# A 2048-node graph network on one core: weight splits moved between two stages, a reordered loop in the first

### What does this kernel compute?

```python
h = relu(layernorm(x));  x = x + gat(h, adj, ...)        # first stage: norm, projection, attention logits
h = relu(layernorm(x));  x = x + diffusion(h, adj, ...)  # X = h, S = adj, two steps, here the first
    Q = Xa @ W1;  K = Xa @ W3
    A = top_p_softmax(Q @ W2 @ K.T, 0.9)                 # per row: keep the largest until 0.9 is reached
    Xf = R @ Xf;  Xa = A @ Xa                            # R = (S + I) / row sums
    Z = Z + (Xf @ U1s[s] + Xa @ U2s[s])
h = relu(layernorm(x));  x = x + two_sided(h, adj)
h = relu(layernorm(x));  x = x + adj @ (h @ weight) + bias
# x: 2048 x 512, adj: 2048 x 2048, float32
```

### What does the change do?

In `project` the first chunk of x is loaded ahead of the weight; the shift of tile t is formed at the end of turn t of VectorE's loop, where it was formed in turn t + 1 behind the measuring of tile t + 1. U2's loads and splits go from `diffuse_first` to `queries`, the low halves behind its last tile. The queries of the first two tiles are copied there from SBUF to SBUF into the ring that `diffuse_first` reads, so that its first two loads from DRAM and TensorE's wait for them are gone. Some buffers move.

```diff
--- before.py
+++ after.py
@@ -273,8 +273,9 @@
             with nc.allow_non_contiguous_dma(reason="attention columns"):
                 for which, source in enumerate((a1, a2)):
                     sp.dma_start(a_cols[:, which, :], columns(source)).then_inc(a_in, 16)
+            load_x(0)
             sp.dma_start(w_sb, weight.rearrange("(k p) n -> p k n", p=P)).then_inc(w_in, 16)
-            for c in range(4):
+            for c in range(1, 4):
                 load_x(c)
             for t in range(NT):
                 wait(sp, adj_cast, t - 3)
@@ -335,15 +336,14 @@
                 dve.tensor_scalar(d_col[:, t, :], ps_d[:, (t % 2) * 2 * H + H:(t % 2 + 1) * 2 * H], 0.0, None,
                                   ALU.add).then_inc(d_kept, 1)
 
+            measure(0)
             place_heads()
-            measure(0)
+            shift(0)
             measure(1)
-            shift(0)
+            shift(1)
             for t in range(2, NT + 4):
                 if t < NT:
                     measure(t)
-                if t - 1 < NT:
-                    shift(t - 1)
                 if t - 2 < NT:
                     keep_turned(t - 2)
                 if t == 2:
@@ -352,6 +352,8 @@
                     keep_both(t - 3)
                 if t >= 4:
                     keep_d(t - 4)
+                if t < NT:
+                    shift(t)
 
             dve.wait_ge(d_kept, NT)
             dve.tensor_reduce(top[:, 0, :], d_col.rearrange("p t h -> p h t"), AXIS.X, ALU.max).then_inc(top_found, 1)
@@ -822,17 +824,21 @@
             chain.link(dve.scalar_tensor_tensor(step[:, 5, :], step[:, 3, :], -0.5, step[:, 4, :], ALU.mult, ALU.mult))
 
 
-def queries(nc, m, t_w1, t_w2, t_w3, q_rows):
+def queries(nc, m, t_w1, t_w2, t_w3, u_keep, u_next, q_rows):
 
     h = m.f32(64, NT, D)
     parts = m.f16(96, NT, 2, D)
     keys, query = m.f32(128, HALF), m.f32(136, N, parts=64)
     h_t, w1_t, w2_sb, ring = m.f32(144, 2, KT, P), m.f32(156, D, parts=64), m.f32(148, 64, parts=64), m.f32(150, 2, D)
-    degrees = m.f32(160, 3, NT)
+    degrees = m.f32(149, 3, NT)
+    u_half, u_in_sb = [m.f16(168, KT, 2, D), m.f16(176, KT, 2, D)], [m.f32(160, KT, D), m.f32(184, KT, D)]
+    q_ring = m.f32(198, 2, P)
     step = m.norm
     with ExitStack() as ctx:
         def sem(name):
             return ctx.enter_context(nc.semaphore("D_" + name))
+
+        u_in, u_high, q_placed = [sem(f"u_in{k}") for k in range(2)], sem("u_high"), sem("q_placed")
 
         w_in, merged, merged_kept = sem("w_in"), sem("merged"), sem("merged_kept")
         ring_done, h_done, high_done, low_done = sem("ring_done"), sem("h_done"), sem("high_done"), sem("low_done")
@@ -846,9 +852,16 @@
             sp.dma_start(w1_t, t_w1).then_inc(w_in, 16)
             sp.dma_start(w2_sb, t_w2).then_inc(w_in, 16)
             sp.dma_start(m.qk_weight[:, :, 64:P], t_w3.rearrange("(k p) n -> p k n", p=P)).then_inc(w_in, 16)
+            for k, source in enumerate((u_keep, u_next)):
+                sp.dma_start(u_in_sb[k], source.rearrange("(k p) n -> p k n", p=P)).then_inc(u_in[k], 16)
+            for t in range(2):
+                sp.wait_ge(qk_kept, 2 * t + 1)
+                for part in (0, 64):
+                    sp.dma_start(q_ring[part:part + 64, t, :], query[:, tile_rows(t)]).then_inc(q_placed, 16)
             sp.wait_ge(qk_kept, 2 * NT)
             sp.dma_start(q_rows.rearrange("(t p) f -> p t f", p=P)[0:64, :, 0:P], query.rearrange("p (t n) -> p t n", n=P)).then_inc(q_stored, 16)
             sp.wait_ge(q_stored, 16)
+            sp.wait_ge(q_placed, 64)
 
         @block.scalar
         def _(act):
@@ -861,6 +874,9 @@
                 act.activation(ring[:, lane, :], h[:, t, :], ACT.Relu, scale=scale, bias=shift).then_inc(ring_done, 1)
                 act.activation(parts[:, t, 0, :], h[:, t, :], ACT.Relu, scale=scale, bias=shift).then_inc(high_done, 1)
             walk(act, tile, 2)
+            for k in range(2):
+                act.wait_ge(u_in[k], 16)
+                act.activation(u_half[k][:, :, 0, :], u_in_sb[k], ACT.Copy, scale=U_SCALE).then_inc(u_high, 1)
 
         @block.gpsimd
         def _(pool):
@@ -907,6 +923,10 @@
             for t in range(NT):
                 tile(t, t % 2, t // 2)
             keep(NT - 1)
+            for k in range(2):
+                dve.wait_ge(u_high, k + 1)
+                dve.scalar_tensor_tensor(u_half[k][:, :, 1, :], u_in_sb[k], U_SCALE, u_half[k][:, :, 0, :],
+                                         ALU.mult, ALU.subtract)
 
         @block.tensor
         def _(pe):
@@ -1048,7 +1068,7 @@
         chain.link(dve.tensor_tensor(s_above, s_above, base, ALU.add))
 
 
-def diffuse_first(nc, m, u_keep, u_next, q_in, q_out, v_rows, xf_rows, y_out):
+def diffuse_first(nc, m, q_in, q_out, v_rows, xf_rows, y_out):
 
 
     x = m.f32(64, NT, D)
@@ -1057,7 +1077,7 @@
     e_of, z = [m.f32(136, N), m.f32(144, N)], m.f32(152, N)
     cand_of, spare, junk_c = [m.f32(160, WINDOW), m.f32(161, WINDOW)], m.f32(162, WINDOW), m.f32(163, WINDOW)
     v, v_half = m.f32(164, D), m.f16(166, 2, D)
-    u_half, u_in_sb = [m.f16(168, KT, 2, D), m.f16(176, KT, 2, D)], [m.f32(152, KT, D), m.f32(144, KT, D)]
+    u_half = [m.f16(168, KT, 2, D), m.f16(176, KT, 2, D)]
     x_t_half = m.f16(188, 2, D)
     at = m.f16(184, 2, 2, 4 * P)
     x_t, xa, xs, y = m.f32(190, D), m.f32(192, D), m.f32(194, D), m.f32(196, D)
@@ -1086,7 +1106,6 @@
         def sem(name):
             return ctx.enter_context(nc.semaphore("E_" + name))
 
-        u_in, u_high, u_low = [sem(f"u_in{k}") for k in range(2)], sem("u_high"), sem("u_low")
         x_t_high, x_t_low = sem("x_t_high"), sem("x_t_low")
         ready, q_landed = sem("ready"), [sem(f"q_landed{k}") for k in range(2)]
         logits, picked, maxed, exp_done, cand_done, consts = (sem("logits"), sem("picked"), sem("maxed"), sem("exp_done"),
@@ -1109,11 +1128,6 @@
         def _(sp):
             def turn(p, lane, group):
                 if isinstance(p, int) and p == -1:
-                    for t in range(2):
-                        for part in (0, 64):
-                            sp.dma_start(q_ring[part:part + 64, t, :], queries_of(q_in, t)).then_inc(q_landed[t], 16)
-                    for k, source in enumerate((u_keep, u_next)):
-                        sp.dma_start(u_in_sb[k], source.rearrange("(k p) n -> p k n", p=P)).then_inc(u_in[k], 16)
                     return
                 if exists(p, 2) and exists(p, 0):
                     sp.wait_ge(logits, p * 4 + 4)
@@ -1230,10 +1244,6 @@
                     dve.wait_ge(ready, 1)
                     pick(0, 0)
                     pick(1, 1)
-                    for k in range(2):
-                        dve.wait_ge(u_high, k + 1)
-                        dve.scalar_tensor_tensor(u_half[k][:, :, 1, :], u_in_sb[k], U_SCALE, u_half[k][:, :, 0, :],
-                                                 ALU.mult, ALU.subtract).then_inc(u_low, 1)
                 elif exists(p, 0):
                     refine(p, lane)
                 else:
@@ -1246,10 +1256,6 @@
         def _(act):
             act.activation(xs[:, 0:1], m.minus_half[:, :], ACT.Exp)
 
-            for k in range(2):
-                act.wait_ge(u_in[k], 16)
-                act.activation(u_half[k][:, :, 0, :], u_in_sb[k], ACT.Copy, scale=U_SCALE).then_inc(u_high, 1)
-
             def keep_high(p, g):
                 act.wait_ge(turned, (p - 1) * 4 + (g + 1))
                 wait(act, product, (p - 1) * 4 + (g - 1))
@@ -1259,8 +1265,6 @@
                 if exists(p, 1):
                     act.wait_ge(maxed, p + 2)
                     wait(act, cut_done, p)
-                    if isinstance(p, int) and p == 0:
-                        act.wait_ge(u_low, 2)
                     act.activation(e_of[1 - lane], ps_logits, ACT.Exp, bias=of(1 - lane, NEG_MAX),
                                    accum_out=of(1 - lane, TOTAL)).then_inc(exp_done, 1)
                     act.activation(cand_of[1 - lane], cand_of[1 - lane], ACT.Exp, bias=of(1 - lane, NEG_MAX)).then_inc(cand_done, 1)
@@ -1323,7 +1327,7 @@
         @block.tensor
         def _(pe):
             def make_logits(t, lane, loads):
-                pe.wait_ge(q_landed[lane], loads * 32)
+                wait(pe, q_landed[lane], loads * 32)
                 wait(pe, exp_done, t)
                 for c in range(2):
                     for half in range(2):
@@ -1334,8 +1338,8 @@
 
             def turn(p, lane, group):
                 if isinstance(p, int) and p == -1:
-                    make_logits(0, 0, 1)
-                    make_logits(1, 1, 1)
+                    make_logits(0, 0, 0)
+                    make_logits(1, 1, 0)
                     return
 
                 def turn_a(g):
@@ -1398,7 +1402,7 @@
                     multiply(2)
                     multiply(3)
                 if exists(p, 2):
-                    make_logits(p + 2, lane, group + 2)
```

(5 more changed lines are left out.)

### Where does the old version spend its time?

The page is one execution under the profiler, slowest core; times in us unless marked ns, Lnnn a source line. Parts: engine busy times, 40 slices in busy tenths (PEclk is TensorE's granted clock), DMA queues, the critical chain, the costliest instruction groups (busy, mean ns, idle before and its releaser), DMA issues. The chain is left out here.

```text
span 2322.5 us, 29904 instructions
## 1 busy us (share of the span) xinstructions
PE 1969.0 (85%) x9067; PEld 873.7 (38%) x9067; DVE 1470.3 (63%) x4333; ACT 1121.6 (48%) x1299; POOL 341.8 (15%) x526
## 2 busy tenths in 40 slices
PE   5799999997555799999997388888888949999999
PEld 3432222222223344444443144443443424444444
DVE  3228999994456767766661698888888847122311
ACT  2467777772114233333333888888888625211100
POOL 1001111110631011111111001001010036000210
PEclk6699999998877899999998699999999979999999
DMA  4340101003661000000002300000000046020001
GB/s 181 138 149 0 37 0 37 1 0 106 267 229 49 13 30 26 31 31 31 31 29 105 109 11 21 21 11 21 10 21 19 10 159 221 0 95 0 0 32 41
DMA packets 59746, 135.03 MB, mean 58 GB/s; under 512 B 7720, under 2 KB 14760, under 8 KB 55528
## 3 DMA queue, kind: packets, MB, share of 16 engines
q1 hardware_dynamic: 59088, 131.64, 16.1%
q10 hardware_dynamic: 544, 2.16, 0.3%
HBM read 94.92 MB, written 38.86 MB: 58 GB/s over the span
## 5 line engine op out<-in xcount | busy, mean ns | idle before, releaser
L601 DVE SCALAR_TENSOR_TENSOR arena<-arena,scratch 128x1024 f32<-128x1024 f32 x256 | 312.9, 1285 | 69.1 <-ACT arena L578 69.1
L578 ACT ACTIVATE arena<-arena,scratch 128x1024 f32<-128x1024 f32 x256 | 273.0, 1138 | 84.1 <-PE banks L650 84.1
L644 PE MATMUL banks<-arena,scratch 128*64 128x512 f32 x1024 | 240.1, 608 | 19.4 <-DVE arena L601 12.6
L1354 PE MATMUL banks<-arena 128*128 128x512 f16 x768 | 177.2, 385 | 22.2 <-DVE arena L1177 22.2
L1768 PE MATMUL banks<-arena 128*128 128x512 f16 x768 | 175.0, 379 | 5.9 <-DVE arena L1545 5.8
L1688 ACT ACTIVATE scratch<-arena 128x2048 int8<-128x2048 f32 x80 | 159.9, 1999 | 32.5 <-DVE arena L1562 30.1
L1694 ACT ACTIVATE scratch<-arena 128x2048 int8<-128x2048 f32 x80 | 159.9, 1998 | 1.6
L644 PEld LDWEIGHTS banks<-arena,scratch 128*64 128x64 f32 x1024 | 68.7, 138 | 188.2 <-issue 127.5
L1805 PE MATMUL banks<-arena 128*128 128x512 f16 x512 | 114.9, 383 | 10.2 <-ACT arena L1714 10.2
L650 PE MATMUL banks<-arena,ones 128*32 128x512 f32 x1024 | 123.1, 598 | 0.0
L1354 PEld LDWEIGHTS banks<-arena 128*128 128x128 f16 x768 | 74.8, 99 | 115.1 <-DVE arena L1177 24.8
(11 more groups left out here) (324 smaller groups left out, 3307.1 us busy)
## 6 DMA issues: line engine op xcount, KB each, us to landing
arena<-in_adj_t SPq DMA_DIRECT2D x16, 1024.0 KB, 4.8
arena<-in_adj SPq DMA_DIRECT2D x16, 1024.0 KB, 8.7
mean_rows<-arena SPq DMA_DIRECT2D x16, 512.0 KB, 5.6
x_rows<-arena SPq DMA_DIRECT2D x32, 256.0 KB, 3.3
y_rows<-arena SPq DMA_DIRECT2D x32, 256.0 KB, 2.0
arena<-y_rows SPq DMA_DIRECT2D x32, 256.0 KB, 3.0
arena<-mean_rows SPq DMA_DIRECT2D x16, 512.0 KB, 5.8
arena<-u_rows SPq DMA_DIRECT2D x3, 2048.0 KB, 9.2
```

The source lines that it names most:

```text
L578: act.activation(weights[:, slot * 4 + q, :], u_all[r % 2][:, q, :], ACT.Exp, bias=bias).then_inc(exp_done, 1)
L601: dve.scalar_tensor_tensor(w, w, d_at(m.dst_floor, t, quad * 4 + q), m.adj_t[:, t, half * HALF:(half + 1) * HALF], ALU.max, ALU.mult).then ...
L644: pe.matmul(ps_sum[pair][64 * q:64 * q + 64, c * BANK:(c + 1) * BANK], own[:, slot, (2 * pair + q) * HD:(2 * pair + q + 1) * HD], weights[ ...
L1354: last = pe.matmul(ps_x, at[:, g % 2, a, j * P:(j + 1) * P], xf[:, 4 * g + j, b, :], start=first and a == b, stop=final and a == 1)
```

### How fast was the old version?

| | before |
|---|---|
| median of 3 runs | 2329.88 us (2327.01 to 2331.13) |
| profiled execution | 2324.35 us, span 2322.5 us |
| mean granted clock of TensorE in it | 0.934 |
| busy PE / DVE / ACT / POOL | 85% / 63% / 48% / 15% |

### What did the forecast say?

A ring of four engines, none busy throughout, was taken to bound the first stage, and TensorE the projection. 11 us there and 8 us from the diffusion made 19 us off 2329.88: 2311 us, between 2302 and 2317.

### Did it help?

New time over old: 0.9838, so faster.

| | before | after |
|---|---|---|
| median, same session | 2328.45 us (4 runs, 2326.49 to 2331.13) | 2290.23 us (4 runs, 2287.54 to 2295.86) |
| ratio after / before | | 0.9838, 95% interval 0.9816 to 0.986 |
| profiled execution | 2324.35 us, span 2322.5 us | 2295.86 us, span 2293.9 us |
| first matmul of the projection with the full weight (us from the start) | 96.4 | 70.3 |
| first matmul of the query stage | 690.9 | 668.7 |

What follows compares the result with a forecast made beforehand.

Steps and rivals of the forecast that it cites:

- the sign: Whole kernel: faster by over 0.2%, chance 0.93; within 0.2%, 0.04; slower, 0.03.
- The ring and its 0.80 us a turn: First stage: ScalarE rectifies, TensorE turns and multiplies, VectorE keeps and shifts; measuring leaves this cycle, 5.13 us becoming 4.33.
- 0.80 us for each of twelve turns, 9.6 us: First stage's loop: every turn gets the last turn's order without measuring, saving 0.80 us twelve times, 9.6 us.
- 11 us for the first stage: Projection, bound by TensorE, moves forward whole by 11 us after the shorter loop and start, adjacency loads keeping up.
- a tail of the range: First loop: being denser, it may bring TensorE the higher clock sooner, so the range reaches further down than up.
- The start, 1.5 us: Front of the first stage: the earlier chunk of x and the first shift give an estimated 1.5 us.
- The diffusion, 8 us: Diffusion: no query wait, exponential not behind the high split, low splits off VectorE, together 8.7 us; what follows moves up 8.
- The half microsecond set aside for a longer query stage: Query stage: low splits fall into VectorE's 6.08 us wait for store and block's end, perhaps prolonging it half a microsecond.
- The way to the other side: Projection: TensorE stays at the low clock, 16 tiles at twice 3.43 us, costing 55 us, 2366 us; slower had chance 0.03.

### Why the forecast had the sign and missed the size

**Main cause.** The forecast was 2311 us, between 2302 and 2317; measured were 2290.23, against 2328.45 before. The time comes mostly from TensorE's clock in the first stage. Before, TensorE waited 1.98 us in each 5.13 us turn of the loop over 16 tiles and ran most of it at 1.2 GHz (granted clock 0.55 over the loop). With the shift formed before the next tile's measuring, it waited 1.20 us, and from its second turn on the loop ran at 2.4 GHz (1.00) with turns of 2.99 us. The projection behind the loop began at 70.3 us instead of 96.4. That the clock follows from TensorE's being busy is shown by the old kernel with nothing but two superfluous matmuls added to each turn: 14 us faster, turns of 3.80 us, small products of 1.05 us instead of 1.89. That the new order is what gave it here is shown by the changed kernel with the old order of the turn put back: 2313.16 us, and turns of 5.13 us again.

**The ring and its 0.80 us a turn.** Right. The forecast took the measuring out of a ring of four engines and read its price from the one turn that had none (4.33 us against 5.13). With only the first stage's part of the change the turns at the low clock took exactly 4.33 us. The order counted for 13 shifts and not twelve, since the one ahead of the loop's first turn gained it too: 10.4 us.

**"0.80 us for each of twelve turns, 9.6 us", and 11 us for the first stage.** This is the step that failed. It priced the new turn with TensorE's rows at the low clock and took the clock for a tail of the range. The projection began 26.0 us earlier (70.34 for 96.35). Of these about 10.4 are the order's and the remaining 15.6 the clock's: 1.34 us in each of the ten turns that the kernel before ran wholly at the low clock, 0.3 in one more, and 1.9 between the last rectify and the projection. The price could be read before: the forecast itself named 1.89 us at the low clock and 1.05 at the high one, 0.84 for the products; with the transposes, 1.11 against 0.66, it is 1.3 us a turn, and one turn of the old order at the high clock took 3.80 us instead of 5.13. Ten such turns are 13 us, and a second likely case at 2311 - 13 = 2298 us would have stood in the forecast. The range stopped at 2302.

**The start, 1.5 us.** Not there in this execution. The rectify of the third tile began at 24.07 us instead of 24.85, but that 0.8 is the order's, as the measuring left the way of the shift. What the loop waits for, the 32 products of the weight with the attention columns, began at 16.73 instead of 16.70: with x loaded first, the weight came 3.3 us later. In two other executions with the same loads these products took 4.16 and 4.01 us instead of 6.98, so the start may also give some 3 us; the profile of the changed kernel does not show it.

**The diffusion, 8 us.** Right. The three terms (2.6 us for the loads of the queries, 1.6 for the high split in front of the exponential, 4.5 for the low ones) sum to 8.7; between the last query and the first search the traces show 8.8 less. With only the diffusion's part of the change the kernel was 8.8 us faster. The half microsecond set aside for a longer query stage was not needed: the block's end waited for the store, 1.5 us longer than for the low splits.

**The way to the other side,** that the new order keeps TensorE at the low clock into the projection: the projection started at the high clock, and its matmuls ran at the same pace before and after.

The Trainium skill says of this gate, under TensorE: Matmul & The Clock Gate, Part 1: The HAM clock gate: "the default state is throttled, and activity releases the throttle." The traces agree: the old loop with added matmuls ran its small products in 1.05 us, without them mostly in 1.89. The same section says that the number of slow matmuls varies between runs of one kernel. That agrees too: with identical code of the first stage one execution ran the loop at the high clock from its second turn on, another changed to it at about 46.7 us.

**What stays open.** The two gains in the traces, 26.0 and 8.8 us, make 34.8 of the 38.2 us; the rest is not traced to a row. By medians the first stage's part alone gives 28.4 us, with an interval of 24.9 to 32.5, and its profile 22.6 at the projection; how often executions run the start or the loop's first turns at the low clock is not known, with one profile of each kernel. The 4 us that the profiled execution of the changed kernel lost between projection and query stage did not show with the first stage's part alone (22.6 us ahead at the projection, 22.6 at the query stage), and their cause is open.

### What carries over to other kernels?

When TensorE sits in a ring of engines and the granted clock reads near the low level, price a shorter turn twice: at the present clock, and with TensorE's rows at the high one, since taking work of another engine out of the ring also shortens TensorE's wait. Here the clock's term (15.6 us) was larger than the order's (10.4). Setup work for a later stage was free where an engine waited for a store and a block's end: 4.49 us of splits fitted into 6.08. A load moved ahead delays the one that it overtakes: x was measured 2.1 us earlier here, the weight came 3.3 later, and the products that need the weight began at the same time.

### What was not expected of the hardware?

Added work made the kernel faster: two superfluous matmuls in each of the first loop's turns, 1.98 us a turn, took 14 us off the whole.

The record of the granted clock can disagree with the durations. Over the first 25 us of the changed kernel it gives 1.00:

```profile
0.00:25.00 25.00, 12.38 (x57) 11.72 (x57) 5.42 (x21) 6.20 (x9) 3.52 (x16) 1.00 0.87 307
```

Yet transposes there took as long as they did at the low clock in the loop before (1.11 us):

```profile
23.55 1.09 PE L418 MATMUL banks<-eye,arena 128*128 128x128 f32 x4
...
29.17 0.66 PE L418 MATMUL banks<-eye,arena 128*128 128x128 f32 x4 [1.28 <-ACT arena L378]
```

Four transposes took 1.09 us at 23.55 and 0.66 at 29.17. So the 1.00 of a stretch is no proof alone; this text takes the clock from the durations of one form of instruction as well.
